# Weight splits by row block in the small network, and two early loads of y into unused columns of xt

### Which function is being tuned?

```python
r = pos @ rpe_pos_w + rpe_pos_b                       # 729 relative positions, 512 wide
for w, b in ((rpe_w1, rpe_b1), (rpe_w2, rpe_b2), (rpe_w3, rpe_b3)):
    r = relu(simple_rms_norm(r)) @ w + b
r = relu(simple_rms_norm(r)) @ rpe_out_w + rpe_out_b   # 1024 wide: the convolution's kernel
...
xn = layernorm(x)
u = silu(xn @ Wu + bu)                                # 1024 channels
v = silu(xn @ Wv + bv)
y = convolution of v with the kernel, channel by channel, over 14x14
x = x + (u * y) @ Wo + bo
t = layernorm(x)
ll, lh, hl, hh = haar_dwt2(t)
h = gelu(interp(ll) @ fc1_w.T + fc1_b)
x = x + haar_idwt2(h @ fc2_w.T + fc2_b, lh, hl, hh)
```

### What was edited?

The network's splits are done one row block (`k`) at a time: ScalarE copies a block, GpSimd subtracts it, and each counts. In the first layer TensorE waits for the block it uses; in later layers it still waits for all blocks of the matrix. For steps 0 and 1 of the first group y goes to the part of `xt` that the two-tile group leaves unused (tile 2, of 512 columns, cut in two), loaded by SyncE in the convolution's stage right behind the first `xt`; the groups' stage begins with y of step 2 and loads y of step 3 ahead of x. The next `xt` also waits until the first two products with y are made. `image_parts` and `load_y` move out of `groups`.

```diff
@@ rel_mlp, TensorE
                     if m == 0 and n == 0:
                         pe.wait_ge(lo_ready, EC * (l - 1) + k + 1)
+                        if l == 1:
+                            pe.wait_ge(w_lo, k + 1)
...
-                pe.wait_ge(w_lo, l if l < L else len(pieces))
+                if l > 1:
+                    pe.wait_ge(w_lo, EC * l)
@@ rel_mlp, ScalarE
-                        nc.scalar.copy(pieces[i][1], stage[i]).then_inc(w_hi, 1)
+                        for k in range(stage[i].shape[1]):
+                            nc.scalar.copy(pieces[i][1][:, k], stage[i][:, k]).then_inc(w_hi, 1)
@@ rel_mlp, GpSimd
-            for n, i in enumerate(SPLIT_AT.values()):
-                pool.wait_ge(w_hi, n + 1)
-                nc.gpsimd.tensor_tensor(pieces[i][2], stage[i], pieces[i][1].bitcast(F32), ALU.subtract).then_inc(w_lo, 1)
+            done = 0
+            for i in SPLIT_AT.values():
+                for k in range(stage[i].shape[1]):
+                    done += 1
+                    pool.wait_ge(w_hi, done)
+                    nc.gpsimd.tensor_tensor(pieces[i][2][:, k], stage[i][:, k], pieces[i][1][:, k].bitcast(F32), ALU.subtract).then_inc(w_lo, 1)
@@ module level, moved out of groups
+def load_y(sp, env, dst, done, g, m, nt):
+
+    rows = slice(m * P // YC, (m + 1) * P // YC)
+    for a, b in image_parts(g, nt):
+        image, pos = divmod(first_tile(g) * P + a, POS)
+        sp.dma_start(dst[:, a:b], env.y_dram[rows, image, :, pos:pos + b - a]).then_inc(done, 16)
@@ convolve, SyncE
             sp.wait_ge(T_ready, CHUNKS)
+            for par in range(2):
+                for half in range(2):
+                    sp.wait_ge(y_stored[par][half], 16 * FIRST_Y * CHUNKS // (2 * DC))
             load_xt(sp, env, 0, tiles(0))
+            for m in range(FIRST_Y):
+                load_y(sp, env, env.first_y[:, m, :], env.first_y_loaded[m], 0, m, tiles(0))
@@ groups, SyncE
-            for par in range(2):
-                for half in range(2):
-                    sp.wait_ge(env.y_stored[par][half], 16 * (CHUNKS // 2 - CHUNKS // (2 * DC)))
-            load_y(0, 0, tiles(0))
+            load_next_y(0, 2, tiles(0))
             load_constants()
-            load_y(0, 1, tiles(0))
...
             for i, (src, _, _) in enumerate(pieces):
                 sp.dma_start(stage(i), src).then_inc(staged[i], 16)
-            load_y(0, 2, tiles(0))
+            load_next_y(0, 3, tiles(0))
             load_x(0, tiles(0))
-            load_y(0, 3, tiles(0))
...
                     sp.wait_ge(xtl_ready, first_tile(g) + cur)
+                    if g == 0:
+                        sp.wait_ge(z_made, halves(g, cur, FIRST_Y))
                     load_xt(sp, env, g + 1, nxt)
@@ groups, VectorE
-                        dve.wait_ge(y_loaded[m % YR], 16 * Y_PARTS * (DC // YR * g + m // YR + 1))
+                        if age == 0 and m < FIRST_Y:
+                            dve.wait_ge(env.first_y_loaded[m], 16 * Y_PARTS)
+                            y_rows = env.first_y[:, m, :]
+                        else:
+                            dve.wait_ge(y_loaded[m % YR], 16 * Y_PARTS * (DC // YR * g + m // YR + (0 if m % YR < FIRST_Y else 1)))
+                            y_rows = y[:, m % YR, :]
@@ metaformer
+                env.first_y = env.xt[:, tiles(0):tiles(0) + 1, :].rearrange("p i (m t) -> p (i m) t", m=FIRST_Y)
```

More of the change, by code:

```diff
@@ L55 @@
 YC = CC // 2
+Y_PARTS = 4
+FIRST_Y = 2
 AR = 4
@@ L284, in _ @@
                             act.wait_ge(prod, 2 * EC * 2)
-                        nc.scalar.copy(pieces[i][1], stage[i]).then_inc(w_hi, 1)
+                        for k in range(stage[i].shape[1]):
+                            nc.scalar.copy(pieces[i][1][:, k], stage[i][:, k]).then_inc(w_hi, 1)
             act.wait_ge(small_loaded, 48)
-            act.wait_ge(w_lo, len(pieces))
+            act.wait_ge(w_lo, EC * L)
             for m in range(DC):
@@ L360, in _ @@
                     add_square(l, m)
-            dve.wait_ge(w_lo, len(pieces))
+            dve.wait_ge(w_lo, EC * L)
             nc.vector.memset(env.a_tile[:, :, W_REL:], 0.0).then_inc(a_padded, 1)
@@ L706, in normalize, with image_parts @@
     nc.vector.tensor_scalar(env.xn[s][:], env.xA[s][:], env.mv[s][:, 0:1], env.rstd[s][:], ALU.subtract, ALU.mult).then_inc(env.normed, 1)
+def image_parts(g, nt):
+    first, end = first_tile(g) * P, (first_tile(g) + nt) * P
+    cuts = [0] + [POS * b - first for b in range(IMAGES) if first < POS * b < end] + [nt * P]
+    parts = list(zip(cuts[:-1], cuts[1:]))
+    while len(parts) < Y_PARTS:
+        a, b = max(parts, key=lambda q: q[1] - q[0])
+        parts.remove((a, b))
+        parts += [(a, (a + b) // 2), ((a + b) // 2, b)]
+    return sorted(parts)
+def load_y(sp, env, dst, done, g, m, nt):
[3 more added lines that the diff above has]
+        sp.dma_start(dst[:, a:b], env.y_dram[rows, image, :, pos:pos + b - a]).then_inc(done, 16)
 def load_xt(sp, env, g, nt):
@@ L968, in groups @@
         W2_AT = (4, 6)
-        Y_PARTS = 4
         def stage(i):
@@ L974, in stage @@
             return (x1, r)[i].rearrange("p i c -> p (i c)").rearrange("p (k n) -> p k n", k=k)
[L976 to L985, removed]
         def halves(g, cur, m):
@@ L1008, in load_x, with load_next_y @@
                 sp.dma_start(in_pairs(x, nt), token_pairs(x_rows, g, nt)).then_inc(x_loaded, 16)
[L1010 to L1015, removed]
-            for par in range(2):
-                for half in range(2):
-                    sp.wait_ge(env.y_stored[par][half], 16 * (CHUNKS // 2 - CHUNKS // (2 * DC)))
-            load_y(0, 0, tiles(0))
+            def load_next_y(g, m, nt):
+                load_y(sp, env, y[:, m % YR, :], y_loaded[m % YR], g, m, nt)
+            load_next_y(0, 2, tiles(0))
             load_constants()
-            load_y(0, 1, tiles(0))
             for par in range(2):
@@ L1045, in step @@
                         sp.wait_ge(z_made, halves(g, cur, m - YR + 1))
-                        load_y(g, m, cur)
+                        load_next_y(g, m, cur)
                 if nxt:
@@ L1051, in step @@
                         sp.wait_ge(z_made, halves(g, cur, m + YR + 1))
-                        load_y(g + 1, m, nxt)
+                        load_next_y(g + 1, m, nxt)
             for g in range(GROUPS + 2):
@@ L1332, in step @@
                             nc.vector.tensor_tensor(z.rearrange("c (e p) -> c e p", e=2), z.rearrange("c (e p) -> c e p", e=2),
-                                                    y[:, m % YR, c].rearrange("c (p e) -> c e p", e=2), ALU.mult).then_inc(z_made, 1)
+                                                    y_rows[:, c].rearrange("c (p e) -> c e p", e=2), ALU.mult).then_inc(z_made, 1)
                             dve.wait_ge(z_made, halves(g, cur, m) + t + 1)
@@ L1417, in metaformer @@
         env.xt_loaded, env.T_ready, env.b_loaded = sem("xt_loaded"), sem("T_ready"), sem("b_loaded")
+        env.first_y_loaded = [sem(f"first_y_loaded{m}") for m in range(FIRST_Y)]
         env.y_stored = [[sem(f"yB_stored{i}{half}") for half in range(2)] for i in range(2)]
```

### What does the profiler show before the change?

One profiled execution on the slowest core, in us unless ns is written; L12 is line 12 of the kernel. 1 busy time (PEld: TensorE's weight loads), 2 busy tenths in 40 slices (PEclk: granted clock), 3 DMA queues, 4 the chain that ended last, 5 costly groups with the idle time before them and its releaser, 6 DMA issues.

```text
span 2876.8 us, 50247 instructions
## 1 busy us (share of the span) xinstructions
PE 2766.8 (96%) x17002; PEld 2391.6 (83%) x17002; DVE 1953.7 (68%) x3834; ACT 988.3 (34%) x1869; POOL 365.6 (13%) x307
## 2 busy tenths in 40 slices
PE   7999999999789989899999999999999999999998
PEld 6777877877679879788888888888888888888888
DVE  5565556555579888567777766666666676767775
ACT  4233333333223223333333333333333333333334
POOL 3021001011200000211111111111111111111110
PEclk9999999999999999999999999999999999999999
DMA  3466676676799999522222232222222222322220
GB/s 138 154 164 175 173 205 166 179 201 185 167 302 331 296 322 320 176 74 78 74 73 73 74 91 79 77 73 73 73 73 73 73 75 89 91 77 77 73 59 30
DMA packets 327699, 385.23 MB, mean 134 GB/s; under 512 B 89342, under 2 KB 239614, under 8 KB 322120
## 3 DMA queue, kind: packets, MB, share of 16 engines
q1 hardware_dynamic: 202936, 274.95, 31.2%
q10 hardware_dynamic: 124656, 108.91, 14.3%
HBM read 221.20 MB, written 162.53 MB: 133 GB/s over the span
## 4 chain that ended last, share of the span: by engine, by line
PE 56%; DVE 1%; issue 1%; SPq 0%; DMA 0%; ACT 0%; POOL 0%; DVEq 0%; POOLq 0%
PE work L1103 28%; PE acc L1103 18%; PE ffn L1103 10%; PE ffn L1128 0%; SPq L1015 0%; DVE zh L1335 0%; DVE u L1332 0%; DVE zl L1337 0%; DMA y<-y_scratch 0%; DVE s L1282 0%; DVE r L1278 0%; DVE xtl L1265 0%; ACT w_hi L1201 0%; ACT u L1220 0%; DVE r L1284 0%
## 5 line engine op out<-in xcount | busy, mean ns | idle before, releaser
L1220 ACT ACTIVATE u<-work,bu 128x512 f32<-128x512 f32 (+1 forms) x200 | 136.0, 680 | 790.2 <-PE work L1103 790.2
L736 DVE STREAM_TRANSPOSE T<-xt 128x672 f32<-128x672 f32 x448 | 344.7, 841 | 61.5 <-PE psB L857 56.1
L1380 DVE TENSOR_TENSOR hl<-hf,hh 128x256 fp32r<-128x256 f32 (+1 forms) x400 | 168.7, 422 | 307.8 <-ACT hh L1240 307.1
L608 PE MATMUL psVA<-wv_hi,xthA 128*128 128x512 f32 x784 | 319.3, 407 | 2.2 <-DVE xtlA L555 2.2
L1103 PE MATMUL work<-xth,wu_hi 128*128 128x512 f32 (+1 forms) x800 | 315.2, 394 | 5.2 <-DVE xtl L1265 5.2
L1103 PE MATMUL acc<-wo_hi,zh 128*128 128x512 f32 x784 | 311.0, 397 | 8.6 <-DVE zl L1337 8.5
L1103 PE MATMUL work<-xth,wu_lo 128*128 128x512 f32 (+1 forms) x800 | 313.7, 392 | 0.0
L1103 PE MATMUL work<-xtl,wu_hi 128*128 128x512 f32 (+1 forms) x800 | 313.1, 391 | 0.0
L608 PE MATMUL psVA<-wv_lo,xthA 128*128 128x512 f32 x784 | 311.3, 397 | 0.0
L608 PE MATMUL psVA<-wv_hi,xtlA 128*128 128x512 f32 x784 | 311.1, 397 | 0.0
L1103 PE MATMUL acc<-wo_lo,zh 128*128 128x512 f32 x784 | 309.8, 395 | 0.0
(11 more groups left out here) (132 smaller groups left out, 5586.9 us busy)
## 6 DMA issues: line engine op xcount, KB each, us to landing
y_scratch<-yB ACTq DMA_DIRECT2D x128, 392.0 KB, 8.6
xA<-in_x SPq DMA_DIRECT2D x98, 256.0 KB, 3.4
xt_scratch<-xtA SPq DMA_DIRECT2D x98, 256.0 KB, 3.5
xt<-xt_scratch SPq DMA_DIRECT2D x24, 1024.0 KB, 7.5
x<-in_x SPq DMA_DIRECT2D x24, 1024.0 KB, 5.0
out<-r SPq DMA_DIRECT2D x23, 1024.0 KB, 5.2
y<-y_scratch SPq DMA_DIRECT2D x232, 98.0 KB, 2.6
xt<-rel_kernel SPq DMA_DIRECT2D x256, 74.5 KB, 7.3
```

Source lines behind the costliest of these rows:

```text
L608: mm = nc.tensor.matmul(psV[s][n][:], a[:, k * P:(k + 1) * P], b[:, k, n * 512:(n + 1) * 512], start=(k == 0 and i == 0), stop=(k == EC - ...
L736: tr = nc.vector.transpose(turned[:, :, jj], windows)
L1220: nc.scalar.activation(u[:, m % 2, 0:n], work[m % 2][:, 0:n], ACT.Silu, bias=bu[:, m:m + 1]).then_inc(u_ready, 1)
L1380: nc.vector.tensor_tensor(hl[:, m % HR, 0:pairs], hf[:, m % 2, 0:pairs], hh[:, m % HR, 0:pairs].bitcast(F32), ALU.subtract).then_inc(hl_re ...
```

### How fast was the old version?

| | us |
|---|---|
| median of 3 runs | 2883.12 |
| profiled execution, its own time | 2878.65 |
| its span | 2876.8 |
| TensorE busy | 2766.8 (96%) |
| VectorE busy | 1953.7 (68%) |
| ScalarE busy | 988.3 (34%) |
| GpSimd busy | 365.6 (13%) |

### What was predicted before the run?

TensorE, busy for 96% of the span, was taken as the bound, so savings in its idle time shift everything behind. Network about 5 plus first group 6 gave about 11 us, so 2872 us, range 2864 to 2880.

### What happened to the run time?

About level: a run takes 0.25% less time than it did.

Over 20 runs each, the changed kernel took 2876.82 us (2866.36 to 2887.97), the kernel before 2884.71 us (2869.65 to 2896.49). The ratio is 0.9975, with a 95% interval of 0.9963 to 0.9987: 3.8 to 10.7 us off the 2884.71, 7.2 us as the estimate.

A forecast was written before the change was run, and what follows sets the result against it.

The forecast's parts named there:

- the price of the late y: First token group: y of step 4, queued behind xt, lands near 1195; part of the wait returns, leaving 6 of 7.5 us.
- The wait at step 2 goes: First token group: y of step 2 goes ahead of two megabytes of weights, so its wait goes, up to 7.5 us.
- The network's first layer ends about 4 us earlier: Network's first layer: products start at about 13.0, not 16.18; matmuls end 3.2 to 4.5 us earlier, taken as 4.
- The second and third layers give another 1 to 2 us: Later network layers: GpSimd starts after a quarter of ScalarE's copy, cutting about 1 us from each of two waits.
- The three more starts: Network splits: three more starts per matrix on ScalarE and GpSimd cost some 0.5 us, mostly hidden.
- Slower, by a collision of the splits and a longer wait at step 4: Smaller splits collide with VectorE's work; y of step 4 stalls TensorE longer than step 2 did: about 2887 us, chance 0.02.

### Why was the prediction right in the time and wrong in its terms?

The time lies in the range given, and the direction was right: 2876.82 us measured, 2872 forecast, a ratio of 0.9975 (0.9963 to 0.9987). The gain of about 11 us came as 7.2 (3.8 to 10.7), and three terms of the sum were mis-sized: the price of the late y, the network's first layer and its second. The profiles place only 4.4 us of the gain, which off 2884.71 would be 2880.3, at the edge of the range; that the time lies well inside it is owed to 2.8 us that no profile places, and so, as far as the runs show, to luck.

**The main cause is the first token group: y of its step 2 no longer waits behind two megabytes of weights.** With y of steps 0 and 1 loaded early and the network untouched, the kernel took 2882.41 us, 0.9986 (0.9969 to 1.0002) of the 2887.23 us that the kernel before took beside it; with the network's splits alone 2884.01 us, 0.9997 (0.9981 to 1.0014). Both intervals hold 1, so the times alone prove neither half; but the five kernels with the early y that were timed over 10 runs or more lie at 0.9968 to 0.9986, the one without it at 0.9997. By the profiles, the head of the groups, up to the second group's first u, took 41.4 and 42.3 us with the old loads and 38.0 to 39.5 in the four kernels with the early y and the changed kernel's order of the rest on SyncE's queue, one profile each: 3.1 us between the means. The network ended at 91.2 and 92.2 us with whole splits and at 89.5 to 91.4 in the four kernels with the changed network: 1.3 us between the means, in ranges that overlap. Together 4.4 us, inside the interval; the other 2.8 us of the estimate no profile places, since the untouched stages vary by more than that.

What blurs the network is TensorE's clock. Up to the third layer's end, 23 and 29 matmuls were some 0.305 us apart in the two profiles with whole splits and 38 to 52 in the four with the changed network; nearly all others were about 0.165 us apart. Less 0.14 us for each of them, the network ends at 88.0 and 88.2 us with whole splits and at 84.1 to 84.4 with the change. So, as an estimate at one clock, the splits win 3.8 us, and the slow matmuls that came with them took back about 2.5.

- *The wait at step 2 goes, for up to 7.5 us: right.* u of step 4 started 15.57 us into the stage and no longer 23.33, 7.8 us earlier (1197.29, taken for the end of that u, is its start). TensorE's wait for z, the product of u and y, was 5.4 us of it; most of the rest was the clock, on which the forecast had no word: the granted clock was 0.50 from 1190 to 1196 in the kernel before, at the end of that wait and behind it, and 1.00 from 1198 to 1206 in the changed kernel.
- *y of step 4 lands some 21 us into the stage, behind weights, x and xt, and about 1.5 us of the gain returns there: the landing right, the price too small.* It was used 21.05 us into the stage, but u of step 4 was there at 16.0, and about 4 us returned. y of steps 3 and 4 came 3.9 and 4.2 us after VectorE was free for it, where the forecast had no wait at step 3, and TensorE waited 1.4, 2.4 and 1.0 us for z. By the second group's first u the lead was 3.4 us in that pair of profiles. The order and the rate of the transfers both bear on it: with y of step 3 ahead of the weights and y of steps 4 and 5 ahead of x and xt, the head fell to 35.6 us; with the weights on ScalarE's queue instead it stayed at 37.8, y of step 3 late by 1.0 and y of step 4, only 1.6 us earlier, by 4.3, while the DMA engines' share was 0.95 to 1.07. The Trainium skill, in "DMA: Bandwidth & Descriptors", section "Issuing engines are not separate DMA queues", says that loads issued by different engines run on the same 16 DMA engines and interleave; that y of step 4 stayed late agrees.
- *The network's first layer ends about 4 us earlier: half of it.* TensorE did start 3.4 us earlier, at 12.80. But in both kernels it was at the lower clock until about 19 us, judged by matmuls that are 0.305 us apart until 18.86 after and 19.05 before and then 0.165 (the granted clock reads 1.00 in both stretches). The matmuls that it won were slow ones: some 10 more at the lower clock, 0.14 us each, are 1.4 us. Layer 1 took 1.9 to 2.3 us less than the 25.5 of before. The slow stretch had been put down to the idle gap; without the gap it was there too.
- *The second and third layers give another 1 to 2 us: wrong for the second.* GpSimd did start earlier, 6.2 us behind the square root and not 7.5, but four blocks took 6.61 us where the whole had taken 4.88. So TensorE's wait for the low part grew from 2.8 to 3.3 us, where 1 us less was forecast. The three more starts had been priced at 0.5 us, mostly hidden; the blocks cost 1.7. VectorE's work now comes between them. Four times the shortest block, 1.27 us, would be 5.1, so most of the 1.7 is, as an estimate, that work and not the starts; no run separates the two. The rows before and after:

```profile
32.98 4.88 POOL L305 TENSOR_TENSOR mlp_wlo<-v_chunk,mlp_whi 128x2048 fp32r<-128x2048 f32 x1 [16.91 <-ACT mlp_whi L285]
```

```profile
29.83 6.61 POOL L314 TENSOR_TENSOR mlp_wlo<-v_chunk,mlp_whi 128x512 fp32r<-128x512 f32 x4 [13.30 <-ACT mlp_whi L291]
```

Behind the second layer's wait, the matmuls ran at the lower clock in all six kernels with a block-split first matrix, 9 to 20 of them, and in the two with a whole one only 1 or 2: the layer took 1.8 to 3.1 us longer. In the kernel that split the later matrices whole, the granted clock there was 0.50 behind a wait of the same 2.82 us as before the change. Why it falls is open: a kernel that brought the first gap back fell too.
- *The third layer did gain*, 25.6 to 26.3 us in five kernels with blocks and 26.8 to 28.2 in three without. The spread is again the clock's, 10 to 20 slow matmuls; less 0.14 us for each, the layer takes 23.7 to 23.8 us with blocks and 25.4 without, an estimate of 1.6 us won. TensorE's wait for the low part did not shrink here either (0.9 us before, 1.1 after). With whole splits two instructions of VectorE took 8.93 us beside two of GpSimd (0.98 when alone). The Trainium skill, in "SBUF — State Buffer", section "SBUF: two separate sides", says that when a VectorE instruction with two inputs in SBUF meets a GpSimd instruction that reads SBUF, whichever starts first holds their shared ports for its whole length. The rows agree. The kernel before, GpSimd and VectorE in the third layer:

```profile
51.81 4.61 POOL L305 TENSOR_TENSOR mlp_wlo<-v_chunk,mlp_whi 128x2048 fp32r<-128x2048 f32 x1 [13.95 <-ACT mlp_whi L285]
56.39 4.80 POOL L305 TENSOR_TENSOR wv_lo<-v_chunk,wv_hi 128x2048 fp32r<-128x2048 f32 x1
...
52.65 8.93 DVE L339 SCALAR_TENSOR_TENSOR mlp_hlo<-mlp_pre_sq,mlp_hhi 128x366 fp32r<-128x366 f32 x2 [0.50 <-ACT mlp_hhi L273]
```

With blocks VectorE gets in between. The changed kernel, VectorE in the third layer:

```profile
52.83 2.52 DVE L348 SCALAR_TENSOR_TENSOR mlp_hlo<-mlp_pre_sq,mlp_hhi 128x366 fp32r<-128x366 f32 x2 [0.78 <-ACT mlp_hhi L278]
55.27 1.98 DVE L359 SCALAR_TENSOR_TENSOR mlp_T<-mlp_T,mlp_pre_sq 128x732 f32<-128x732 f32 x1
57.18 1.09 DVE L336 SCALAR_TENSOR_TENSOR mlp_pre_sq<-mlp_R,mlp_bias,mlp_ps 128x366 f32<-128x366 f32 x2
```

It is still slowed: beside the longer blocks of the output weights, later in that layer, the same pair of instructions took 4.29 and 3.16 us.

*Slower, by a collision of the splits and a longer wait at step 4:* its first part was there, at 0.4 us more wait in the second layer. Its second was not as told: y of step 4 was late by 4.2 us, but TensorE's longest wait for z there was 2.4 us where step 2 had cost 5.4, and about 4 us of the 7.8 were given back. Neither outweighed what was won.

### What carries over to other kernels?

When a load is moved ahead of a bulk transfer, add up the bytes that are issued ahead of each later load too, in all queues: the next tile in line inherits the wait. When a TensorE gap is closed, price the matmuls that fill it at the clock of that moment, and look at the clock behind the next gap before counting the gain; to compare two profiles, count the matmuls at the lower clock in each. Where a change of some microseconds acts in short stages, compare the stages: a single span said 8.7 us slower here, and 20 runs 7 us faster.

### What did the runs show that was not expected?

- The lower clock returned after a wait of 2.82 us in one kernel and not after the same 2.82 us in two others; a stretch of six microseconds then held 20 matmuls and not 36.
- Splitting a GpSimd pass of 4.88 us into four made it 6.61 us where VectorE is busy; the output weights took 11.27 us in four blocks and had taken 4.80 and 4.55 in two.
- Two stages that no kernel of this study altered before their last loads, the v stage and the convolution, spread by 6 and 20 us between profiles, beside an effect of 7.2.
